# Eight attention cores: the first unit's four bias tables loaded as eight halves

### What does this kernel compute?

```python
Q = rope((layernorm(x) @ Wq) per head)            # 16 heads, 1024 rows
K = rope((ctx @ Wk) per head); V = ctx @ Wv       # 4 heads, 6404 keys
scores = Q @ K.T * D**-0.5
rel = clip(abs(i - j), 0, 383)
scores = where(mask, scores + rel_pos_bias[:, rel], -1e9)
x = x + softmax(scores) @ V @ Wo
x = x + tanh(layernorm(x) @ weight @ aux_weight1 @ aux_weight2 + bias)
```

### What does the change do?

Each of the four tables of unit 0 is loaded in two transfers of 128 rows of 512 words, 256 KB each. The first halves stay in the items 5 to 8; the second halves go out in the items 9 to 12 and have a semaphore of their own for each head. VectorE waits for it before the pieces of chunk 5. The later units keep whole tables.

```diff
--- before.py
+++ after.py
@@ -238,6 +238,7 @@
         self.a_ps = ctx.enter_context(nc.psum_tensor("a_ps", [P, A_BUFS, 512], F32))
 
         self.s_table = [sem(f"s_table{r}") for r in range(REP)]
+        self.s_table_end = [sem(f"s_table_end{r}") for r in range(REP)]
         self.s_seek = sem("s_seek")
         self.s_out = [sem(f"s_out{i}") for i in range(PARTS)]
         self.s_copied = sem("s_copied")
@@ -248,6 +249,12 @@
 
     def bank(self, u, i):
         return self.a_ps[:, (u * RING_ITEMS + i) % A_BUFS, :]
+
+    def load_half_table(self, sp, bias_scr, r, half):
+        row, width_half = bias_scr[r:r + 1, :], BAND_SLOTS * P // 2
+        loaded = self.s_table_end[r] if half else self.s_table[r]
+        sp.dma_start(self.table[:, r, half * width_half:(half + 1) * width_half],
+                     bass.AP(row.tensor, row.offset + half * width_half, [[1, P], [1, width_half]])).then_inc(loaded, 16)
 
     def load_head_table(self, sp, bias_scr, u, r):
         row = bias_scr[u * REP + r:u * REP + r + 1, :]
@@ -323,6 +330,8 @@
         dve.wait_ge(self.s_seek, u * RING_ITEMS + i + 1)
         if near_chunk(c):
             dve.wait_ge(self.s_table[r], (u + 1) * 16)
+            if u == 0 and c > NEAR_AT:
+                dve.wait_ge(self.s_table_end[r], 16)
             after(dve, self.s_taken, n - 2)
             dve.tensor_tensor_reduce(self.near_sum[:, n % 2, :], self.bank(u, i),
                                      self.table[:, r, (c - NEAR_AT) * CHUNK:(c - NEAR_AT + 1) * CHUNK], 1.0, LEAST, ALU.add, ALU.max,
@@ -622,8 +631,8 @@
                     sp.wait_ge(s_bias_out, 16)
                     sp.wait_ge(s_q_seek, 32)
                     sp.wait_ge(s_qout, 96)
-                if 5 <= n < 5 + REP:
-                    shared.load_head_table(sp, scr["bias"], 0, n - 5)
+                if 5 <= n < 5 + 2 * REP:
+                    shared.load_half_table(sp, scr["bias"], (n - 5) % REP, (n - 5) // REP)
                 if n == ITEMS - 4:
 
                     sp.wait_ge(s_spare, CHUNKS)
```

### What did one profiled run look like?

How to read it: one execution, slowest core, us unless ns; L and a number is a source line. 1 busy time by engine, 2 the same in 40 slices (tenths; PEclk the granted TensorE clock), 3 DMA queues, 4 the chain that set the end, 5 groups by cost and what they waited for, 6 DMA issues and landing times.

```text
span 367.7 us, 6859 instructions; the slowest of 8 cores (360.1 to 367.7 us)
## 1 busy us (share of the span) xinstructions
PE 305.3 (83%) x2536; PEld 183.5 (50%) x2536; DVE 298.5 (81%) x493; ACT 228.4 (62%) x410; POOL 201.4 (55%) x182
## 2 busy tenths in 40 slices
PE   1469896889797499998969879879977897999994
PEld 1366453444442136555546546546644564666772
DVE  3478896687999848999967998997898899688654
ACT  5057744444642159896569768657967774758764
POOL 2019995577796534464535645444644555498740
PEclk9869997999999769999999989999999999999999
DMA  6993588996685765096120019612001600000000
GB/s 178 249 281 101 134 152 180 306 249 171 161 231 160 179 163 140 2 241 161 45 55 5 3 29 232 142 44 61 3 2 38 192 2 1 4 2 2 2 2 7
DMA packets 26513, 39.61 MB, mean 108 GB/s; under 512 B 7312, under 2 KB 18320, under 8 KB 26416
## 3 DMA queue, kind: packets, MB, share of 16 engines
q1 hardware_dynamic: 26480, 39.18, 41.8%
HBM read 28.79 MB, written 5.15 MB: 92 GB/s over the span
## 4 chain that ended last, share of the span: by engine, by line
DVE 28%; PE 19%; issue 7%; ACT 6%; DMA 4%; SPq 0%; DVEq 0%; ACTq 0%
DVE best L342 9%; DVE prob_lo L1241 8%; PE s_ps L1083 4%; PE o_ps L1101 4%; PE s_ps L1090 4%; DMA table_words<-bias_scr 4%; DVE s_ps L1234 3%; ACT prob L1182 3%; DVE near_sum L327 2%; PE o_ps L1103 2%; PE a_ps L281 2%; ACT seen_words L314 2%; DVE tops L331 2%; DVE best L353 2%; PE a_ps L1120 1%
## 5 line engine op out<-in xcount | busy, mean ns | idle before, releaser
L1325 POOL TENSOR_TENSOR prob_lo<-prob 128x512 bf16<-128x512 f32 x101 | 117.1, 1161 | 106.5 <-ACT prob L1182 106.3
L1182 ACT ACTIVATE prob<-s_ps 128x512 f32<-128x512 f32 x204 | 122.8, 617 | 55.6 <-PE s_ps L1090 34.7
L1241 DVE TENSOR_TENSOR prob_lo<-prob 128x512 bf16<-128x512 f32 x103 | 85.8, 838 | 24.0 <-ACT prob L1182 23.5
L1101 PE MATMUL o_ps<-values,prob 128*128 128x129 f16 x816 | 98.3, 221 | 4.7 <-DVE prob_lo L1241 3.8
L1103 PE MATMUL o_ps<-values,prob_lo 128*128 128x65 f16 x816 | 92.9, 193 | 0.0
L1101 PEld LDWEIGHTS o_ps<-values,prob 128*128 128x128 bf16 x816 | 75.6, 98 | 32.4 <-DVE prob_lo L1241 7.9
L281 PE MATMUL a_ps<-k_slot,q_seek 128*128 128x512 f16 (+1 forms) x208 | 74.6, 386 | 17.2 <-DVE tops L331 6.9
L1083 PE MATMUL s_ps<-q_hihi,k_slot 128*128 128x512 f16 x204 | 79.0, 388 | 7.3 <-ACT prob L1182 4.7
L1103 PEld LDWEIGHTS o_ps<-values,prob_lo 128*128 128x128 bf16 x816 | 73.6, 98 | 22.2 <-issue 0.5
L1090 PE MATMUL s_ps<-q_low,k_slot 128*128 128x512 f16 x204 | 78.5, 387 | 0.3 <-ACT q_low L295 0.3
L314 ACT ACTIVATE seen_words<-a_ps 128x512 bf16<-128x512 f32 x90 | 55.9, 645 | 0.9 <-DVE best L342 0.4
(11 more groups left out here) (127 smaller groups left out, 300.3 us busy)
## 6 DMA issues: line engine op xcount, KB each, us to landing
table_words<-bias_scr SPq DMA_DIRECT2D x16, 512.0 KB, 8.3
tab<-in_cs_k SPq DMA_DIRECT2D x13, 512.0 KB, 7.1
ctxT<-in_ctxT SPq DMA_DIRECT2D x6, 512.0 KB, 9.1
k_slot<-k_scr SPq DMA_DIRECT2D x24, 128.0 KB, 3.6
k_slot<-k_scr SPq DMA_DIRECT2D x12, 256.0 KB, 8.4
k_scr<-k_slot SPq DMA_DIRECT2D x8, 256.0 KB, 4.1
table_words<-in_wq SPq DMA_DIRECT2D x2, 512.0 KB, 13.2
k_slot<-k_slot SPq DMA_DIRECT2D x8, 128.0 KB, 3.0
```

What stands on the lines that cost most here:

```text
L1101: pe.matmul(acc, prob_hi[:, n % P_BUFS, rows, 1], values[:, t, u, :], start=(place == 0 and r % 2 == 0), stop=False, skip_group_check=True)
L1182: act.activation(prob[:, n % P_BUFS, :], s_ps[:, n % S_BUFS, :], ACT.Exp, scale=1.0 / SCALE).then_inc(s_exp, 1)
L1241: dve.tensor_tensor(prob_lo[:, n % P_BUFS, :], prob[:, n % P_BUFS, :], prob_hi[:, n % P_BUFS, :, 1], ALU.subtract).then_inc(s_lo, 1)
L1325: pool.tensor_tensor(prob_lo[:, n % P_BUFS, :], prob[:, n % P_BUFS, :], prob_hi[:, n % P_BUFS, :, 1], ALU.subtract).then_inc(s_plo, 1)
```

### How fast was the old version?

| | |
|---|---|
| time, median of 3 | 371.91 us (370.51 to 373.79) |
| the profiled execution's own time | 369.48 us |
| its span on the slowest core | 367.7 us |
| spans of the 8 cores | 360.1 to 367.7 us |
| TensorE busy | 305.3 us (83%) |
| VectorE busy | 298.5 us (81%) |
| ScalarE busy | 228.4 us (62%) |
| GpSimd busy | 201.4 us (55%) |

### What did the forecast say?

The prediction took VectorE as the engine the projection stage runs on, with table loads delaying what is issued behind them on the shared DMA queue. Sum: 371.9 - 2.8 + 1.2 = 370.3 us, range 367.0 to 373.5 us.

### Faster or slower?

The edit cost 0.84% of the run time.

The changed kernel took 373.16 us in the median of 21 executions, the kernel before 370.77 us in 21 beside it: a ratio of 1.0084, interval [1.0062, 1.0107], that is 0.0084 x 370.8 = 3.1 us slower. The ratio leaves disturbed executions out, so it is not quite the quotient of the medians. The profiled execution took 372.84 us, its slowest core (core 7) 371.0 us, the others 359.9 to 370.1 us.

A forecast was written before the change was run, and what follows sets the result against it.

The forecast's parts named there:

- The gain in front: Projection stage: 256 KB less ahead of a rotary table and 256 KB less beside it shorten VectorE's pauses, 2.8 us saved.
- the long pause before item 9: VectorE's 2.95 us idle before the item at 68.28 us, ending about when a rotary table lands; about 2 us should go.
- The price of the returned megabyte: The 1 MB returning between about 75 and 86 us partly delays rotary tables needed from 86 to 92 us: 1.2 us back.
- The hollow: Stretch from 80 to 86 us with DMA queue share 0.45, into which part of the returned 1 MB was to fit.
- The other side's mechanism: Returned megabyte delays rotary tables and key stores twice, by 3.5 us; early pause shrinks only 1 us: about 374.4 us.

### Why was the prediction wrong?

The forecast was 370.3 us, 1.6 us faster; the kernel became 3.1 us slower. The main cause is a wait of VectorE for the second halves of the last two heads: 5.5 us before the near sums (the sums of scores and bias table) on core 2, 3.05 and 2.47 us, and 4.0 us in the mean of the eight cores; none in the kernel before. With the second halves one key item later still, the kernel was 0.96% slower than before; with the same loads and no near sum that needs them, 0.17%. The wait alone is 2.9 us of time there, and the intervals of the two ratios, [1.0063, 1.0130] and [0.9977, 1.0056], don't meet. In the changed kernel itself about 2.5 us of the wait are lost. In the rest of it VectorE would have stood for the rotary table of item 15: on core 2 this landed at 91.1 us, the wait ended at 92.95 us, and item 15 began at 93.56 us.

Step by step, in us over the kernel before, by the mean start of key item 15 after item 6 over the eight cores of the profiled executions (38.7 us before; a mean is good to some 0.4 to 0.9 us, an estimate from the spread of the cores):

| | predicted | measured | from |
|---|---|---|---|
| less traffic in front, items 5 to 8 | -2.8 | -1.9 to -2.3 | 36.4 and 36.8 us, second halves moved to item 15 or later and not waited for |
| traffic returned, items 9 to 12 | +1.2 | +1.2 to +2.1 | 38.0 and 38.5 us, second halves there, not waited for |
| waiting for the second halves | 0 | +2.5 | 41.0 and 40.5 us in two runs of the change, against 38.5 and 38.0 us without the wait |
| sum at item 15 | -1.6 | +1.9 to +2.3 | 40.5 and 41.0 us |

- *"The second halves are first used two key items after their load, some 7 us, which suffices."* This step failed, and it turned the sign. The items were counted in the program, as if SyncE and VectorE were in the same item. SyncE waits for each item's finished low part before it stores it, so it runs behind: on core 2 it issued its item 12's load, the last half, at 84.74 us, when VectorE had begun its item 14 at 84.66 us. The timeline of before showed the lag: the last table load, in item 8, was issued at 68.08 us, and VectorE began item 9 at 68.28 us. VectorE came to the near sum that needs the third head's half at 86.73 us, 6.7 us after that half's issue at 80.01 us, and the half took 9.5 us. It would have come to the last head's sum 0.6 us later, 2.6 us after the issue, and that half took 8.0 us. With an item more of lateness the stretch to item 15 grew from 40.5 to 44.4 us.
- *"Four more issues on the queue cost under a microsecond and nothing waits on them."* The first part is wrong too. Between the key terms of item 6 and those of item 15 SyncE spent 22.9 us on 37 issues before and 28.2 us on 42 after, in the mean of the eight cores, though a quiet issue of a load takes 0.3 to 0.7 us. On core 2 the last half's own issue took 2.12 us and the store ahead of it 3.13 us; that store took 2.92 us before as well, so its slowness is not the change's. How much of the delay comes from longer issues was not measured apart.
- *The gain in front*, 2.0 us of the long pause before item 9 and 0.8 us behind it. Right in kind, too large. The forecast took bytes over rate, 512 KB for 2 us. The first table landed 0.7 us sooner with half its bytes (5.4 for 6.1 us in the mean of the cores) and the rotary table behind it 0.5 us sooner, and the long pause shrank from 2.95 to 2.09 us on core 2. The gain grew from table to table, to 3.6 us for the fourth (7.6 for 11.1 us). Over all, 1.9 to 2.3 us came in, where 2.8 were forecast.
- *The price of the returned megabyte.* Right in kind, and if anything too small, 1.2 to 2.1 us. The hollow that was to take a part of it, from 80 to 86 us on core 2, went from a DMA share of 0.45 to 0.90 but only from 133 to 138 GB/s, and the rotary table for item 15 took 10.6 us instead of 8.3 us. The size depends on the place: with the second halves in the items 15 to 18 the stage lost 5.2 us after item 15 and the kernel was 0.88% slower; in the items 19 to 22 two issues took 7.19 us (2.74 us before) and delayed the hand-over to attention. Two halves in each of the items 7 and 8 cost the whole early gain and 1.9 us more, with no wait for a table at all.
- *"Everything after the projection moves along unchanged."* This held for the change itself. From item 15 to the first exponential little changed (39.8 us before, 40.0 us after), and the time from the first exponential to the end was 234.1 us before and 233.7 us after. Where the wait was made longer it didn't hold in full: 5.4 us of difference at the first exponential became 2.9 us in the times.
- *The other side's mechanism*, rotary tables and stores delayed by the returned traffic, to 374.4 us, named the right direction and came near the time, but for another reason: it put 3.5 us on traffic, which cost 1.2 to 2.1 us, and nothing on the wait that the change itself added.

The queue is not strictly in order. On core 2 the half issued at 80.01 us landed at 89.5 us and the rotary table issued at 80.51 us at 91.1 us, behind it; but a 64 KB store issued at 81.05 us landed at 90.2 us, ahead of that rotary table. The Trainium skill, "DMA: Bandwidth & Descriptors", section "Queues, rings and completion order", states that each DMA engine takes descriptors in ring order, while a later one may finish its write before an earlier one. The trace agrees.

The same page of the Trainium skill, section "Anatomy of one DMA — SWDGE (gpsimd) path", gives a fit for loads from the GpSimd path of about 2.0 us plus the bytes at 436 GB/s. By it, an estimate, 256 KB less would save 0.6 us of a landing. These loads come from SyncE; the measured 0.7 us for the first table is nearer to it than to the 1.1 us that a 240 GB/s rate gives, but the tables behind gained 1.5 us and more, for the loads ahead of them shrank too.

What stays open: the division between wait and traffic rests on traces of single executions. The times are less clear, as the metric takes the slowest of eight cores, whose spans lie some 10 us apart. With the loads in the items 9 to 12 and no wait, two timings gave ratios of 1.0015 and 1.0065 [1.0028, 1.0102], the second no better than the change beside it (1.0060). By the mean span of the eight cores it lay 0.5 us above the kernel before and the change 1.7 us. Of the 3.1 us, 1.9 to 2.3 us are found in the stage; the rest wasn't located. Why single issues block SyncE, by count of transfers or of packets, was not tried.

### What carries over to other kernels?

Before a load is moved later, measure its slack in time: from the issue on the queue to the consumer's demand, not in loop items, since the issuing engine can run items behind the consumer. Compare that with the slowest landing in that stretch under the traffic that the change itself will put there. And price half a transfer from landings rather than by its own bytes: here half the bytes saved an eighth of the first table's landing time and a third of the fourth's, which had three lighter loads ahead of it, and the other half must still be paid where it lands. Last, a wait costs only what it adds to the wait that would have come next: 5.5 us of idle time were 2.5 us of delay here.

### What did the runs show of the hardware?

- The issue of a transfer by SyncE is not always cheap. It is 0.3 to 0.7 us as a rule, and at times several microseconds: 3.13 and 2.12 us in the changed kernel, 2.12 and 4.67 us (two issues) with two halves in an item, 7.19 us (two issues) with late halves at the end. The kernel before has such issues too, 2.74 us for the two at the end, and 2.92 us from 84.27 to 87.19 us of core 2, while the DMA share was 0.18; so it doesn't take busy DMA engines. Everything behind in SyncE's program is late by that much.
- The first 256 KB table half took 4.5 to 6.0 us from issue to landing on the eight cores, the first 512 KB table 5.6 to 6.6 us in the same place; later halves took up to 9.6 us.
- A DMA share near 1 doesn't mean a high rate: in the changed kernel a share of 0.90 moved 138 GB/s from 80 to 86 us, and 0.90 moved 275 GB/s from 62 to 68 us.
- Transfers of one queue need not land in order of issue: a 64 KB store issued 0.54 us behind a 512 KB load landed 0.9 us ahead of it (90.2 and 91.1 us).
